# Background products moved between the scores and the values of each attention step

**Profile.** The page is one execution under the profiler, slowest core; times in us unless marked ns, Lnnn a source line. Parts: engine busy times, 40 slices in busy tenths (PEclk is TensorE's granted clock), DMA queues, the critical chain, the costliest instruction groups (busy, mean ns, idle before and its releaser), DMA issues.

```text
span 871.8 us, 12288 instructions; the slowest of 8 cores (864.7 to 871.8 us)
## 1 busy us (share of the span) xinstructions
PE 798.7 (92%) x3538; PEld 337.1 (39%) x3609; DVE 526.8 (60%) x496; ACT 575.3 (66%) x593; POOL 209.3 (24%) x339
## 2 busy tenths in 40 slices
PE   0399999999499999999999999999999999999875
PEld 0144444443144344434444444444444444444331
DVE  2043379986695245555756575666765667566674
ACT  2045100004399789899988888989888898888412
POOL 4043100000000013520322333223322223221343
PEclk9789999999699999999999999999999999999988
DMA  9997494453550000070121011110111011111043
GB/s 179 188 236 176 63 179 79 80 80 69 191 194 1 1 1 1 5 142 1 41 56 37 26 37 46 40 38 25 37 37 49 25 38 37 40 46 36 25 107 111
DMA packets 81844, 60.99 MB, mean 70 GB/s; under 512 B 68979, under 2 KB 71156, under 8 KB 80756
## 3 DMA queue, kind: packets, MB, share of 16 engines
q1 hardware_dynamic: 76230, 51.43, 23.5%
q0 software_dynamic: 5552, 8.78, 6.7%
HBM read 43.82 MB, written 8.39 MB: 60 GB/s over the span
## 4 chain that ended last, share of the span: by engine, by line
PE 88%; DMA 6%; DVE 3%; issue 1%; ACT 1%; POOL 0%; SPq 0%; DVEq 0%; POOLq 0%; ACTq 0%
PE psA L593 26%; PE psB L612 25%; PE psB L549 9%; PE psA L549 9%; PE psB L665 5%; PE psB L637 5%; PE psB L458 4%; DMA U<-hr 4%; PE psA L665 1%; PE psB L669 1%; PE psA L637 1%; PE psB L460 1%; DMA x1g<-wim 1%; DMA xs<-x 1%; DVE rec L805 0%
## 5 line engine op out<-in xcount | busy, mean ns | idle before, releaser
L946 ACT ACTIVATE xs<-psA 128x1024 bf16<-128x1024 f32 x512 | 514.3, 1023 | 187.8 <-PE psA L593 172.8
L805 DVE RECIPROCAL rec<-psB 64x512 f32<-64x512 f32 x64 | 214.7, 3355 | 155.5 <-PE psB L612 154.6
L593 PE MATMUL psA<-hr,U 128*128 128x512 bf16 x1004 | 301.8, 381 | 3.4 <-issue 0.9
L612 PE MATMUL psB<-xs,U 128*128 128x512 bf16 x1003 | 301.8, 381 | 0.9
L612 PEld LDWEIGHTS psB<-xs,U 128*128 128x128 bf16 x1024 | 99.8, 98 | 122.5 <-issue 3.0
L593 PEld LDWEIGHTS psA<-hr,U 128*128 128x128 bf16 x1024 | 89.3, 97 | 139.6 <-issue 57.2
L549 PE MATMUL psA<-W,U 128*128 128x512 bf16 x377 | 90.2, 397 | 36.8 <-DMA U<-hr 36.4
L325 POOL TENSOR_SCALAR vv<-mv 128x1 f32<-128x1 f32 x64 | 16.7, 261 | 339.0 <-DVE mv L716 338.7
L348 POOL COPY hr<-U 64x512 bf16<-64x512 bf16 x64 | 39.6, 619 | 213.5 <-PE psA L593 134.5
L549 PE MATMUL psB<-W,U 128*128 128x512 bf16 x376 | 84.4, 379 | 0.4
L549 PEld LDWEIGHTS psA<-W,U 128*128 128x128 bf16 x384 | 38.7, 101 | 86.0 <-issue 44.1
(11 more groups left out here) (125 smaller groups left out, 512.4 us busy)
## 6 DMA issues: line engine op xcount, KB each, us to landing
xs<-x SPq DMA_DIRECT2D x32, 512.0 KB, 4.6
out<-x1g SPq DMA_DIRECT2D x15, 512.0 KB, 2.6
xs<-wrm SPq DMA_DIRECT2D x4, 1024.0 KB, 6.6
x1g<-wim SPq DMA_DIRECT2D x4, 1024.0 KB, 5.8
W<-wvt POOLq DMA_DIRECT2D x2, 1024.0 KB, 21.3
W<-wkpt POOLq DMA_DIRECT2D x1, 2048.0 KB, 25.3
W<-wqpt POOLq DMA_DIRECT2D x1, 2048.0 KB, 19.2
W<-wot POOLq DMA_DIRECT2D x1, 2048.0 KB, 15.8
```

The costliest lines, as they stand in the source:

```text
L593: ins = e.matmul(ps[:, 512 * k:512 * k + 512], U1[:, T * (h // 2) + 128 * kt:T * (h // 2) + 128 * kt + 128], qz[:, QG * (hc % NB):QG * (hc ...
L612: ins = e.matmul(pv, U2[:, o:o + 128], PT[:, 1024 * (i % NB) + 512 * k:1024 * (i % NB) + 512 * k + 512], start=(kt == 0), stop=(kt == NT - 1))
L805: e.reciprocal(rec[o:o + 64, :], pv[l:l + 64, :]).then_inc(v_rc, 1)
L946: e.activation(slot(PT, i, NB), pss_of(i), AF.Exp, scale=0.125).then_inc(a_exp, 1)
```

**Timings so far.**

| | before |
|---|---|
| median of 3 runs | 872.5 us (872.14 to 872.73) |
| profiled execution's own time | 873.29 us |
| its span on the slowest core | 871.8 us (cores: 864.7 to 871.8) |
| TensorE busy | 798.7 us, 92% |
| ScalarE busy | 575.3 us, 66% |
| VectorE busy | 526.8 us, 60% |
| chain that ended last | TensorE 88%, DMA 6%, VectorE 3% |

**Reference program.**

```python
x = x + _layernorm(_L0_attn_ref(_layernorm(x), Wq, Wk, Wv, Wo))
x = x + _layernorm(_L0_ffn_ref(_layernorm(x), w_freq_real, w_freq_imag, bias))
# _L0_attn_ref: q, k, v = x @ W.T; rope on q and k;
#   att = softmax(q k^T * DH ** -0.5); out = (att v) @ Wo.T
# _L0_ffn_ref: real(ifft(fft(x) @ w)) + bias
```

**Patch.** Within each step the background portion is issued before the two matmuls of the values, not after them. The first call in the step, the scores for step i+2, stays where it was. Every matmul keeps its operands, its PSUM tile and its semaphore waits.

```diff
         for i in range(NI):
             if i + 2 < NI:
                 scores(i + 2)
+            behind(i)
             values(i)
-            behind(i)
         for i in range(NI, NI + 8):
             behind(i)
```

**Forecast.** The prediction took TensorE to bound the attention loop, with no gain there. Two waits of 0.43 us summed to 0.86 us at most; half to two thirds of it gave 873.0 us, range 871.6 to 874.8.

**After the run.** Change in run time: +0.23%.

| | before | after |
|---|---|---|
| median of 20 runs each | 872.14 us | 874.32 us |
| ratio after to before | | 1.0023 (95% interval 1.0015 to 1.0030) |
| profiled execution: own time, span | 873.29 us, 871.8 us | 876.70 us, 875.1 us |
| spans of the cores | 864.7 to 871.8 us | 864.5 to 875.1 us |
| TensorE busy | 798.7 us | 798.6 us |

The change made the kernel slower by 0.23%, some 2.0 us (872.14 x 0.0023; 1.3 to 2.6). Undisturbed runs alone are compared in every ratio here.

A forecast was written before the change was run, and what follows sets the result against it.

The forecast's parts named there:

- the end of the loop: After the last step: last values come behind two background matmuls, so reciprocal, multiply and last output projection start 0.43 us later.
- wait for ScalarE's copy: While M is built, TensorE's single 1.03 us wait: two values matmuls now come behind it, about 0.43 us more.
- TensorE is the limit in the loop: Attention loop: exponentials idled 172.8 us waiting for scores; a step with one background matmul is five matmul starts, 1.07 us.
- steps without a wait cost the same in either order: Attention loop: TensorE issues without a pause in steps with one background matmul, so reordering the same matmuls costs the same.
- the background fills no open wait: Within each step: values and scores wait for the same exponential, so values can already run; no gain expected in the loop.
- two places could pay: Only the wait for ScalarE's copy while M is built and the end of the loop could pay, 0.43 us each.
- the sum of 0.86 us at most: Whole kernel: 0.43 us at the wait for ScalarE's copy plus 0.43 us at the end of the loop.
- half to two thirds of the sum: Whole kernel: the share of the 0.86 us taken as the expected loss, giving 873.0 us.
- the likeliest case, no change within 0.2%: Whole kernel: time within 0.2% of before, chance 0.75.
- The rival that each of the 39 pieces of M would pay: Building M: copy wait opens at each piece's first matmul, 39 x 0.43 = 17 us, 889 us; small part of 0.17.

**Why the kernel became slower, and where the prediction was right or wrong.**

The main cause: TensorE runs its queue in order, and at four of its waits in and right behind the attention loop two matmuls, 0.43 us, no longer run while something is being waited for. In three steps it is the background product that waits, for another engine. The two matmuls of values used to stand ahead of it and were done by then; now they stand behind the wait. At the end of the loop it is the other way round: the last output projection waits for a chain of VectorE that starts with the last values. Two background matmuls that used to run during this chain now stand ahead of the values and delay the chain. In the steps without a wait the new order costs nothing. With the new order in only four of the 512 steps (12, 62, 168 and the last) the kernel took 1.0017 times the time before (1.0007 to 1.0028); with the old order in those four and the new one in all others it took 0.9998 (0.9988 to 1.0008). In step 12 the background waits for the first weights of the matrix M that VectorE folds, in step 62 for a copy of ScalarE, in step 168 for a sum of VectorE. The whole change measured 1.0023 (1.0015 to 1.0030), and 1.0023 again (1.0013 to 1.0033).

The Trainium skill says the same of the queue in "TensorE: Matmul & The Clock Gate", Part 3: matmuls start and end strictly in program order. The traces agree: no values matmul passed the waiting background matmul in step 62, where the wait grew from 1.0 to 1.5 us on all eight cores.

Where the 2.0 us are, from the starts of ScalarE's exponentials, one in each step and counted from 0 (means over all cores of the kernels with the old order in a place against those with the new one; the one with more attention ahead of step 12's wait is left out in the first row):

| place | what it costs |
|---|---|
| wait for the first folded weights, step 12 | 0.4 us (first background matmul to exponential 56: 54.8 against 55.2 us) |
| wait for ScalarE's copy, step 62 | 0.44 us (exponential 62 to 84: 29.37 against 29.81 us) |
| steps 168 and on | 0.2 us (exponential 148 to 511: 409.7 against 409.9 us) |
| end of the loop, last exponential to VectorE's last instruction | 0.8 us (52.4 against 53.2 us), 0.43 of it the wait |

They sum to 1.8 us, within the measured 1.3 to 2.6. The first row scatters from core to core, 54.1 to 56.0 us, since the clock rises at different times after the wait. With half of the time at the lower level taken off it is 52.6 to 52.7 us on all 24 cores with the old order in step 12, and 53.0 to 53.1 us on all 32 with the new one: some 0.4 us, paid everywhere.

Two stretches aren't in the table, since they hold events of a microsecond and more that come and go in kernels of either order. From exponential 56 to 62 most cores lose 1.6 us to the clock (29 of 32 with the old order in step 12, 24 of 32 with the new one). Between 84 and 148 a few wait for the output weights: 7 of the 40 cores in the five profiles with the new order in steps before that point, none of 24 in the three without. That is one or two cores in each of four profiles and none in the fifth, too few to say whether the order has a part in it.

Point by point:

- That TensorE is the limit in the loop and that steps without a wait cost the same in either order was right: 1.07 us for a step with one background matmul before and 1.08 us after, and with the new order in all steps but four no loss was left.
- That the values wait for the same exponential as the scores just ahead of them, so that the background fills no open wait and nothing is gained, was right: with the new order in all steps but four the ratio was 0.9998, no gain either.
- That the wait for ScalarE's copy and the end of the loop would each cost 0.43 us was right: 1.0 to 1.5 us, and 2.7 to 3.1 us of idle time, on every core.
- Wrong was "two places could pay", and with it the sum of 0.86 us at most. The longest wait of TensorE in the attention loop, 10 to 13 us in step 12 for the weights of M that VectorE folds, was not among them. It is a wait at a background product, as the one for ScalarE's copy is, and it cost some 0.4 us too. It ends at 234 us, ahead of the stretches that the prediction was read from. TensorE's row on the page before, the busy tenths in 40 slices of the span, had the sign of it, the 4 in slice 11:

  ```profile
  PE   0399999999499999999999999999999999999875
  ```

  Deferring the background of steps 12 to 14, so that three more steps of attention stood ahead of this wait, shortened it from 11.4 to 8.5 us and the kernel by 0.19% (0.9981, 0.9971 to 0.9991): the same mechanism with the opposite sign. A small wait in step 168, 0.12 us in the changed kernel and 0.31 us with the new order in four steps alone, was missed as well.
- Wrong was also to take only half to two thirds of the sum. At the three long places, steps 12 and 62 and the end of the loop, it was paid in full on all cores. The clock probably added to the last: with the old last step, 0 of 32 profiled cores (four kernels) had 13 or 14 weight loads at the slow spacing of 0.43 us in the last output projection, and 6 had none; with the new last step 6 of 32 had 13 or 14, and every core had some. The others had 6 to 8. The mean time of the end of the loop rose by 0.8 us, 0.43 of which is the wait. This rests on counts over profiles; with the new order in the last step alone the ratio was 1.0007 (0.9999 to 1.0016), which can't tell the clock's share from none.
- The forecast of 873.0 us lies 1.3 us below the measured median. It had a loss of 0.5 us where 2.0 us were measured. The range of 871.6 to 874.8 us held the median because it was wide, not because the sum was right, and the likeliest case, no change within 0.2%, was missed by a little: it was given 0.75, and slower by more than 0.2%, which came with 0.23% (0.15 to 0.30), 0.17.
- The rival that each of the 39 pieces of M would pay (889 us) didn't happen. One wait for a copy was there before, and the same one after.

Two differences between the two profiles must not be read as the loss. On two cores after, TensorE waited 1.4 and 1.5 us for the output weights, the slowest core among them; the kernel with the loss removed had that on two cores too, and the second profile of the changed kernel had it on none. And the first wait is set by transfers that differ by 3 us between the cores of one execution.

**What to carry to other kernels.**

When work is reordered in an in-order queue, list every wait in that queue, over the whole run and not only in the steady stretch, and ask for each what now stands behind it that stood ahead of it. Ask too what work ran while another engine's chain was being waited for, and whether it still does. Here the change cost some 0.4 us at each of three places, 0.1 at a fourth, and nothing that could be measured in the steps without a wait. Put work whose inputs are surely there ahead of work that may wait. A gain from moving work ahead of a wait can be cut by the next wait behind it and by the clock: of three steps moved, 2.9 us, only some 1.6 us reached the time, after 0.6 us for a new wait and more time at the lower clock.

**What the runs showed of the hardware that was not expected.**

The idle time of 2.7 us ahead of the last output projection was followed by a fall of TensorE to its 1.2 GHz level on 26 of 32 cores, and after 3.1 us it fell on 32 of 32 (weight loads 0.43 us apart instead of 0.215 us). How long it then stayed there differed between cores with the same instructions: 6 to 8 matmuls on most, 13 or 14 on some. So a wait longer by 0.43 us can cost a single core more than 0.43 us: with the new last step the slowest of the eight cores took 53.6 to 55.0 us from the last exponential to VectorE's last instruction, with the old one 53.1 to 53.3 us. This link is seen in eight profiles and wasn't tested by itself.

The clock also fell without any idle time. While M is built, TensorE does nothing for 2.65 us but matmuls of a single column (L467 and L469). On 53 of the 64 cores in the eight profiles the clock fell to 1.2 GHz within 1.2 us of their end, and the six steps there took mostly 11.5 to 11.8 us, where the other 11 cores took 10.2. Core 0 of the kernel before, the stretch that ends with these matmuls and the one behind it (busy time and instructions of PE, PEld, DVE, ACT, POOL, then granted clock, DMA share, GB/s):

```profile
289.00:292.80 3.80, 3.80 (x51) 2.54 (x48) 2.57 (x1) 2.29 (x3) 0.00 (x0) 1.00 0.00 0
292.80:296.40 3.60, 3.60 (x13) 1.12 (x11) 1.47 (x2) 1.67 (x4) 0.00 (x0) 0.53 0.00 0
```
